# A recurrence with attention: a bf16 copy of the score for the maximum, and a new order of the mixing operations

## The chip, the cores and the metric

The kernel runs on 1 core of a Trainium2 chip. The metric is the device time of one execution in microseconds. The change lies in one stage of eight, a GRU with attention.

## What is computed

The program is eight stages on a tensor x of 2 batches, 512 positions and 128 features. The third stage, the one that is changed, normalises x, runs this recurrence over the 512 positions, and adds the result to x:

```python
def step(h, x_t):
    hid = jnp.broadcast_to(h[:, None, :], (Bn, Sn, Hn))
    combined = jnp.concatenate([hid, enc_hiddens], axis=2)
    score = jnp.tanh(jnp.einsum('bsk,kh->bsh', combined, W_att))
    score = jnp.einsum('bsh,h->bs', score, V_att[:, 0])
    attn = jax.nn.softmax(score, axis=-1)
    context = jnp.einsum('bs,bsh->bh', attn, enc_hiddens)
    inp = jnp.concatenate([x_t, context], axis=1)
    gz, gr, gh = jnp.split(inp @ Wi + b, 3, axis=1)
    rz, rr, rh = jnp.split(h @ Uh, 3, axis=1)
    z = jax.nn.sigmoid(gz + rz)
    r = jax.nn.sigmoid(gr + rr)
    hh = jnp.tanh(gh + r * rh)
    h_new = z * h + (1.0 - z) * hh
    return (h_new, h_new)
```

There are 77 encoder positions. Step t + 1 needs the h of step t, so the 512 steps cannot overlap within a batch. The two batches are independent of each other.

## The kernel before

Features lie on the 128 partitions. The two batches are two lanes, c = 0 and c = 1, and every tile has a column or a slice for each lane. All of it is in `gru_stage`. A preparation block first builds constants and the terms that do not depend on h: `encp` (the encoder's share of the attention), `encg` (the context's product with each gate's weights, for every encoder position) and `gx` (x's share of the gates). POOL makes `vrep` there, a 128 x 128 matrix whose every column is V_att, so that one matmul gives the score on all partitions at once.

The recurrence is one block in which each engine has its own written order; semaphores, counted by the helper `Steps`, join them. For one lane a step goes like this:

- TensorE, `attend` (L922): adds W_att times the change of h to the attention sum in PSUM. The sums live on in PSUM, so only the change `dh` is multiplied. Behind it come `recur` (L930) for gates r and z.
- ScalarE, `tanh` (L957): the tile `th`.
- TensorE, `scores` (L939): `vrep` times `th` in fp32; then `recur_candidate` (L934), which completes the gates in PSUM.
- VectorE, `top` (L996): the negated maximum `ntop` over the 77 scores.
- ScalarE, `exp` (L961): exp(score - maximum) with its sum `esum`, read out by a second instruction.
- VectorE, `mix`: the reciprocal of the sum (L1000); three weighings of `encg` by exp, each with an accumulator that a second instruction reads out (L987: r, z, and hm for the candidate); then `zr` (L991), the arguments of both gates, and `in` (L991 too, tile `g_hin`), the candidate's.
- ScalarE, `candidate`: tanh of half of zr (L966, tile `g_tzr`), from which the sigmoids follow, then the candidate itself (L969, tile `g_hh`), which reads `tzr` and `in`.
- POOL makes 1 - z (L1036, `omz`); VectorE, `update` (L1013), makes `dh`; POOL adds it to the history (L1040).

The engines take the lanes in turn. ScalarE's written order is tanh(0, t), candidate(1, t - 1), exp(0, t), tanh(1, t), candidate(0, t), exp(1, t). VectorE's is mix(1, t - 1), top(0, t), update(1, t - 1), mix(0, t), top(1, t), update(0, t). TensorE does all of lane 0's step, then all of lane 1's. Every 128 steps `fill` restarts the sums in PSUM.

Of the kernel before, what the change touches and what calls it, by code (L numbers as in the profile page):

```python
# [7 lines left out]
BF16 = mybir.dt.bfloat16  # L8
U8 = mybir.dt.uint8
ALU = mybir.AluOpType  # L10
ACT = mybir.ActivationFunctionType
AX = mybir.AxisListType.X
# [3 lines left out]
B, T, D, S = 2, 512, 128, 77  # L16
NT = B * T
P = 128
# [789 lines left out]
def gru_stage(k, w):  # L808

    nc, ps = k.nc, k.ps  # L810
    with ExitStack() as ctx:
        def sb(name, shape, dt=F32):
            return ctx.enter_context(nc.sbuf_tensor("g_" + name, shape, dt))
# [5 lines left out]
        zero = sb("zero", [P, 1])  # L819
        uhh = sb("uhh", [P, D])  # L820
        vrep = sb("vrep", [P, P])
        hist = sb("hist", [P, B, T + 1])
        dh = [sb(f"dh{i}", [P, B]) for i in range(2)]
        th, e = sb("th", [P, B, S]), sb("e", [P, B, S])
# [7 lines left out]

        with ExitStack() as pctx:
            pre = Steps(k, "gpre", 2, pe="encp c0 c1 c2 g0 g1 g2", dve="encp_s c0_s c1_s c2_s")
            ev = Steps(k, "gev", 1, dve="gx0 gx1 gx2", act="ax0 ax1 ax2", pool="h0 warm identb uhh vrep0 vrep1 zero")
            block = pctx.enter_context(nc.Block())

            @block.tensor
            def _(pe):
                for c in range(B):  # L840
                    nc.tensor.matmul(ps[:, 4 * c, 0:S], w["att_e"], k.ctxT[:, c], start=True, stop=True).then_inc(*pre.sem("encp", c))
                for g in range(3):
                    for c in range(B):
                        if g:
                            pe.wait_ge(*pre.at(f"c{g - 1}_s", c))
                        nc.tensor.matmul(ps[:, 4 * c + 1, 0:S], w["wic"][:, g * D:(g + 1) * D], k.ctxT[:, c],
                                         start=True, stop=True).then_inc(*pre.sem(f"c{g}", c))
                for g in range(3):
                    for c in range(B):
                        if g >= 2:  # L850
                            pe.wait_ge(*ev.at(("ax" if c else "gx") + str(g - 2)))
                        nc.tensor.matmul(ps[:, 4 * c + 2 + g % 2], w["wix"][:, g * D:(g + 1) * D], k.xn[:, c],
                                         start=True, stop=True).then_inc(*pre.sem(f"g{g}", c))
                pe.wait_ge(*pre.at("encp_s", 0))
                pe.wait_ge(*ev.at("identb"))
                for i in range(12):
                    nc.tensor.matmul(ps[:, 0], identb[:], warm[:], start=True, stop=True)

            @block.scalar
            def _(act):  # L860
                nc.scalar.preload_act_table(ACT.Tanh)
                for g in range(3):
                    act.wait_ge(*pre.at(f"g{g}", 1))
                    nc.scalar.activation(gx[:, 1, g], ps[:, 6 + g % 2], ACT.Identity, bias=w["bi"][:, g:g + 1])\
                        .then_inc(*ev.sem(f"ax{g}"))
                act.wait_ge(*ev.at("ax2"))

            @block.gpsimd
            def _(pool):
                nc.gpsimd.tensor_copy(hist[:, :, 0], k.cond[:]).then_inc(*ev.sem("h0"))  # L870
                nc.gpsimd.memset(warm[:], 1.0).then_inc(*ev.sem("warm"))
                nc.gpsimd.tensor_copy(identb[:], k.ident[:]).then_inc(*ev.sem("identb"))
                nc.gpsimd.tensor_scalar(uhh[:], w["uh"][:, 2 * D:3 * D], 0.5, None, ALU.mult).then_inc(*ev.sem("uhh"))
                for c in range(B):
                    nc.gpsimd.tensor_copy(vrep[:, 64 * c:64 * c + 64], w["v"].broadcast_to([P, 64])).then_inc(*ev.sem(f"vrep{c}"))
                pool.wait_ge(*ev.at("vrep1"))
                nc.gpsimd.memset(zero[:], 0.0).then_inc(*ev.sem("zero"))
                pool.wait_ge(*ev.at("zero"))

            @block.vector  # L880
            def _(dve):
                V = nc.vector
                for c in range(B):
                    dve.wait_ge(*pre.at("encp", c))
                    V.tensor_copy(encp[:, c], ps[:, 4 * c, 0:S]).then_inc(*pre.sem("encp_s", c))
                for g in range(3):
                    for c in range(B):
                        dve.wait_ge(*pre.at(f"c{g}", c))
                        V.tensor_copy(encg[:, g, c], ps[:, 4 * c + 1, 0:S]).then_inc(*pre.sem(f"c{g}_s", c))
                for g in range(3):  # L890
                    dve.wait_ge(*pre.at(f"g{g}", 0))
                    V.tensor_scalar(gx[:, 0, g], ps[:, 2 + g % 2], w["bi"][:, g:g + 1], None, ALU.add).then_inc(*ev.sem(f"gx{g}"))
                dve.wait_ge(*ev.at("gx2"))

        SPAN = P
        att = [ps[:, 4 * c, 0:S] for c in range(B)]
        score = [ps[:, 4 * c + 1, 0:S] for c in range(B)]

        gates = [ps[:, 4 * c + 2, 0:3 * SPAN].rearrange("p (g n) -> p g n", n=SPAN) for c in range(B)]
        plain = [ps[:, 4 * c + 2, 3 * SPAN:3 * SPAN + 1] for c in range(B)]  # L900

        st = Steps(k, "g", 2, pe="att score gates", act="tanh exp tzr cand",
                   dve="top sinv r z hm zr in dh", pool="omz h")
        summed = k.semaphore("g_summed")
        with nc.Block() as block:
            @block.tensor
            def _(pe):
# [28 lines left out]

                def scores(c, t):
                    pe.wait_ge(*st.at("tanh", c, t))
                    M(score[c], vrep[:], th[:, c], start=True, stop=True, skip_group_check=True).then_inc(*st.sem("score", c))  # L939

                for t in range(T):
# [9 lines left out]
            @block.scalar  # L951
            def _(act):
                A = nc.scalar.activation

                def tanh(c, t):
                    act.wait_ge(*st.at("att", c, t))
                    A(th[:, c], att[c], ACT.Tanh).then_inc(*st.sem("tanh", c))  # L957

                def exp(c, t):
                    act.wait_ge(*st.at("top", c, t))  # L960
                    A(e[:, c], score[c], ACT.Exp, bias=ntop[:, c:c + 1], accum_out=esum[:, c:c + 1])\  # L961
                        .then_inc(*st.sem("exp", c))

                def candidate(c, t):
                    act.wait_ge(*st.at("zr", c, t))
                    A(tzr[:, c], zr[:, c], ACT.Tanh, scale=0.5).then_inc(*st.sem("tzr", c))  # L966
                    act.wait_ge(*st.at("tzr", c, t))
                    act.wait_ge(*st.at("in", c, t))
                    A(hh[:, c:c + 1], plain[c], ACT.Tanh, bias=hin[:, c:c + 1], scale=tzr[:, c, 1:2])\  # L969
                        .then_inc(*st.sem("cand", c))  # L970

                for t in range(T):
                    tanh(0, t)
                    if t:
                        candidate(1, t - 1)
                    exp(0, t)
                    tanh(1, t)
                    candidate(0, t)
                    exp(1, t)
                candidate(1, T - 1)  # L980

            @block.vector
            def _(dve):
# [8 lines left out]
                        .then_inc(*st.sem(name, c))  # L992

                def top(c, t):
                    dve.wait_ge(*st.at("score", c, t))
                    V.tensor_reduce(ntop[:, c:c + 1], score[c], AX, ALU.max, negate=True).then_inc(*st.sem("top", c))  # L996

                def mix(c, t):
                    dve.wait_ge(*st.at("exp", c, t))
                    V.reciprocal(sinv[:, c:c + 1], esum[:, c:c + 1]).then_inc(*st.sem("sinv", c))  # L1000
                    weigh("r", 1, c)
                    weigh("z", 0, c)
                    weigh("hm", 2, c)
                    dve.wait_ge(*st.at("z", c, t))
                    dve.wait_ge(*st.at("gates", c, t))
                    fma("zr", c, zr[:, c], mac[:, c, 0:2], sinv[:, c:c + 1], gates[c][:, 0:2, t % SPAN])
                    dve.wait_ge(*st.at("hm", c, t))
                    fma("in", c, hin[:, c:c + 1], mac[:, c, 2:3], sinv[:, c:c + 1], gates[c][:, 2, t % SPAN:t % SPAN + 1])

                def update(c, t):  # L1010
                    dve.wait_ge(*st.at("cand", c, t))
                    dve.wait_ge(*st.at("omz", c, t))
                    V.scalar_tensor_tensor(out=dh[1 - t % 2][:, c:c + 1], in0=hh[:, c:c + 1], scalar=hist[:, c, t:t + 1],  # L1013
                                           in1=omz[:, c:c + 1], op0=ALU.subtract, op1=ALU.mult).then_inc(*st.sem("dh", c))

# [1601 lines left out]
```

## Time and profile before

| | |
|---|---|
| median of 3 runs | 4437.57 us (4436.25 to 4446.17) |
| the profiled execution | 4437.57 us, of which the profile's span is 4435.8 us |
| busy over the span | TensorE 84%, its weight loads 47%, VectorE 62%, ScalarE 52%, POOL 15% |
| first and last dh of the recurrence (VectorE, L1013) | 255.3 and 2136.3 us |

PE is TensorE's matmuls, PEld its weight loads, DVE is VectorE, ACT is ScalarE, POOL is GpSimd. A row of the timeline gives start, length, engine, line and operation; an idle time before it stands in brackets with what ended it. The recurrence fills 1881 us of the span, 1024 lane steps.

### The profile page before, as it was taken

Reading aid. Unit: us, or ns where it says so; the run is one execution under the profiler, and the core shown is the slowest. Engines: PE = TensorE matmul, PEld = TensorE weight load, DVE = VectorE, ACT = ScalarE, POOL = GpSimd, SP = SyncE. Lnnn points to the kernel's source line nnn. Section 1 sums busy time; section 2 is a strip of 40 time slices with the busy share of each in tenths; the row PEclk is TensorE's granted clock in tenths of the full one; section 3 lists DMA queues with packets and bytes.
Section 4 is the critical chain, followed back from the end, with each engine's and each line's share of the span. In section 5 each row is a group of like instructions: output and inputs, shape, how many; then the busy total and the mean of one; then the engine's idle time right before and its main releaser. Section 6 shows DMA issues by size and latency. Waiting matters only on the chain. (4 is left out here: it accounts for less than half of the span.)

```text
span 4435.8 us, 67916 instructions
## 1 busy us (share of the span) xinstructions
PE 3725.5 (84%) x19244; PEld 2085.3 (47%) x19244; DVE 2758.7 (62%) x13500; ACT 2299.3 (52%) x6560; POOL 656.7 (15%) x2307
## 2 busy tenths in 40 slices
PE   7888888888888888888899999678888888888768
PEld 2366666666666666666433334223333333333222
DVE  3457777777777777777534543556666666666534
ACT  5356666666666666666433334135555555555433
POOL 0322222222222222222320000310000000000002
PEclk9999999999999999999999999578888888888879
DMA  0100000000000000000110000011111111111000
GB/s 9 57 1 1 1 1 1 1 1 1 1 1 1 1 1 1 1 1 1 36 38 1 1 1 3 26 64 46 61 48 57 48 62 47 61 47 46 26 27 5
DMA packets 48773, 93.56 MB, mean 21 GB/s; under 512 B 11296, under 2 KB 31792, under 8 KB 48144
## 3 DMA queue, kind: packets, MB, share of 16 engines
q1 hardware_dynamic: 48400, 89.22, 6.2%
q8 instruction: 156, 2.56, 0.2%
q14 instruction: 217, 1.78, 0.1%
HBM read 72.88 MB, written 15.39 MB: 20 GB/s over the span
## 5 line engine op out<-in xcount | busy, mean ns | idle before, releaser
L2249 ACT ACTIVATE t_ex<-ps 128x1024 f32<-128x1024 f32 (+1 forms) x480 | 472.1, 1021 | 574.6 <-PE ps L2196 561.1
L922 PE MATMUL ps<-g_dh,w_p 128*128 128x77 f32 x2032 | 453.0, 304 | 353.1 <-DVE g_dh L1013 353.1
L930 PE MATMUL ps<-g_dh,w_p 128*128 128x128 f32 x4064 | 662.6, 285 | 0.0
L2344 DVE TENSOR_REDUCE t_ncol<-ps 128x1 f32<-128x512 f32 x768 | 486.4, 682 | 155.1 <-PE ps L2169 154.6
L922 PEld LDWEIGHTS ps<-g_dh,w_p 128*128 128x128 f32 x2032 | 302.1, 188 | 547.6 <-DVE g_dh L1013 547.6
L987 DVE SCALAR_TENSOR_TENSOR g_used<-g_encg,g_e 128x77 f32<-128x77 f32 x3072 | 550.0, 229 | 0.0
L930 PEld LDWEIGHTS ps<-g_dh,w_p 128*128 128x128 f32 x4064 | 535.1, 191 | 0.0
L939 PE MATMUL ps<-g_th,g_vrep 128*128 128x77 f32 x2048 | 453.9, 303 | 0.0
L957 ACT ACTIVATE g_th<-ps 128x77 f32<-128x77 f32 x1024 | 242.4, 237 | 384.3 <-PE ps L922 384.3
L934 PE MATMUL ps<-g_dh,g_uhh 128*128 128x129 f32 x2032 | 437.0, 297 | 0.0
L996 DVE TENSOR_REDUCE g_ntop<-ps 128x1 f32<-128x77 f32 x1024 | 243.0, 237 | 248.2 <-PE ps L939 196.8
L969 ACT ACTIVATE g_hh<-ps,g_hin,g_tzr 128x1 f32<-128x1 f32 x1024 | 360.0, 352 | 34.4
L2169 PE MATMUL ps<-t_kst,t_qst 96*128 96x512 bf16 x768 | 305.8, 463 | 76.7 <-DVE t_ncol L2344 58.4
L961 ACT ACTIVATE g_e<-ps,g_ntop 128x77 f32<-128x77 f32 x1024 | 333.9, 326 | 59.8 <-DVE g_ntop L996 11.1
L1036 POOL TENSOR_SCALAR g_omz<-g_tzr 128x1 f32<-128x1 f32 x1024 | 194.7, 190 | 1043.6 <-ACT g_tzr L966 1043.6
L966 ACT ACTIVATE g_tzr<-g_zr 128x2 f32<-128x2 f32 x1024 | 208.1, 203 | 219.2 <-DVE g_zr L991 163.8
L939 PEld LDWEIGHTS ps<-g_th,g_vrep 128*128 128x128 f32 x2048 | 304.6, 188 | 27.7
L934 PEld LDWEIGHTS ps<-g_dh,g_uhh 128*128 128x128 f32 x2032 | 308.5, 192 | 0.0
L1000 DVE RECIPROCAL g_sinv<-g_esum 128x1 f32<-128x1 f32 x1024 | 167.0, 163 | 205.7 <-ACT g_e L961 152.9
L1013 DVE SCALAR_TENSOR_TENSOR g_dh<-g_hh,g_hist,g_omz 128x1 f32<-128x1 f32 x1024 | 224.4, 219 | 83.7 <-ACT g_hh L969 60.9
L1040 POOL TENSOR_TENSOR g_hist<-g_hist,g_dh 128x1 f32<-128x1 f32 x1024 | 194.5, 190 | 465.4 <-DVE g_dh L1013 465.4
L987 DVE DVE_READ_ACCUMULATOR g_used<-g_encg,g_e 128x1 f32 x3072 | 251.9, 82 | 0.0
(483 smaller groups left out, 5482.3 us busy)
## 6 DMA issues: line engine op xcount, KB each, us to landing
t_qst<-t_turn_q SPq DMA_DIRECT2D x288, 96.0 KB
t_kst<-t_turn_k SPq DMA_DIRECT2D x144, 96.0 KB
t_turn_q<-t_part SPq DMA_DIRECT2D x24, 384.0 KB, 2.5
t_turn_k<-t_part SPq DMA_DIRECT2D x12, 384.0 KB, 3.3
t_wf<-in_t_wf SPq DMA_DIRECT2D x6, 514.5 KB, 5.6
m_experts<-in_experts SPq DMA_DIRECT2D x1, 3072.0 KB, 12.3
t_wa<-in_t_wa SPq DMA_DIRECT2D x6, 448.0 KB, 3.5
t_wx<-in_t_wx SPq DMA_DIRECT2D x6, 448.0 KB, 4.4
```

Of the source, the lines that this page charges most:

```text
L922: M(att[c], w["att_h"], moved(c, t, S), start=False, stop=True, skip_group_check=True).then_inc(*st.sem("att", c))
L930: return M(gates[c][:, g], w["uh"][:, g * D:(g + 1) * D], moved(c, t, SPAN), start=False, stop=False, skip_group_check=True)
L934: M(ps[:, 4 * c + 2, 2 * SPAN:3 * SPAN + 1], uhh[:], moved(c, t, SPAN + 1), start=False, stop=True, skip_group_check=True).then_inc(*st.se ...
L939: M(score[c], vrep[:], th[:, c], start=True, stop=True, skip_group_check=True).then_inc(*st.sem("score", c))
L957: A(th[:, c], att[c], ACT.Tanh).then_inc(*st.sem("tanh", c))
L961: A(e[:, c], score[c], ACT.Exp, bias=ntop[:, c:c + 1], accum_out=esum[:, c:c + 1])\
L969: A(hh[:, c:c + 1], plain[c], ACT.Tanh, bias=hin[:, c:c + 1], scale=tzr[:, c, 1:2])\
L987: V.scalar_tensor_tensor(out=used[:, c, g], in0=encg[:, g, c], scalar=1.0, in1=e[:, c], op0=ALU.mult, op1=ALU.mult, accum_out=mac[:, c, g: ...
L996: V.tensor_reduce(ntop[:, c:c + 1], score[c], AX, ALU.max, negate=True).then_inc(*st.sem("top", c))
L2169: M(ps[:, at], qst[0:SHIFT_ROW, c, h, t * P:(t + 1) * P], kst[0:SHIFT_ROW, c, h], start=True, stop=True)\
L2249: A(ex[0:kw, slot[pf, c, l, n]], ps[0:kw, at:at + 2], ACT.Exp, scale=SCALE).then_inc(*st.sem(f"{pf}e{n}", c))
L2344: V.tensor_reduce(ncol[:, c, n % TT, n // TT:n // TT + 1], ps[:, at], AX, ALU.max, negate=True)\
```

## The change

There are three edits, all in the recurrence, and one constant for them.

1. `scores` issues one more matmul ahead of the fp32 one. It reads the upper halves of the fp32 words of `th` as bf16 and `vrepb`, a bf16 copy of `vrep` that POOL makes in the preparation, and writes its own bank, `rough`. `top` takes the maximum of `rough` in place of `score`. `exp` still reads the fp32 score; it now waits for the score and for the maximum. The softmax divides the shift out again.
2. In `mix`, `zr` is issued before the weighing hm and not behind it. hm and `in` follow.
3. Order of waits: `candidate` waits for `in` before it waits for `tzr`; `update` waits for the history's h of the step before, then for `omz`, then for the candidate.

```diff
--- before.py
+++ after.py
@@ -819,6 +819,7 @@
         zero = sb("zero", [P, 1])
         uhh = sb("uhh", [P, D])
         vrep = sb("vrep", [P, P])
+        vrepb = sb("vrepb", [P, P], BF16)
         hist = sb("hist", [P, B, T + 1])
         dh = [sb(f"dh{i}", [P, B]) for i in range(2)]
         th, e = sb("th", [P, B, S]), sb("e", [P, B, S])
@@ -832,7 +833,7 @@
 
         with ExitStack() as pctx:
             pre = Steps(k, "gpre", 2, pe="encp c0 c1 c2 g0 g1 g2", dve="encp_s c0_s c1_s c2_s")
-            ev = Steps(k, "gev", 1, dve="gx0 gx1 gx2", act="ax0 ax1 ax2", pool="h0 warm identb uhh vrep0 vrep1 zero")
+            ev = Steps(k, "gev", 1, dve="gx0 gx1 gx2", act="ax0 ax1 ax2", pool="h0 warm identb uhh vrep0 vrep1 vrepb zero")
             block = pctx.enter_context(nc.Block())
 
             @block.tensor
@@ -874,6 +875,7 @@
                 for c in range(B):
                     nc.gpsimd.tensor_copy(vrep[:, 64 * c:64 * c + 64], w["v"].broadcast_to([P, 64])).then_inc(*ev.sem(f"vrep{c}"))
                 pool.wait_ge(*ev.at("vrep1"))
+                nc.gpsimd.tensor_copy(vrepb[:], vrep[:]).then_inc(*ev.sem("vrepb"))
                 nc.gpsimd.memset(zero[:], 0.0).then_inc(*ev.sem("zero"))
                 pool.wait_ge(*ev.at("zero"))
 
@@ -895,12 +897,14 @@
         SPAN = P
         att = [ps[:, 4 * c, 0:S] for c in range(B)]
         score = [ps[:, 4 * c + 1, 0:S] for c in range(B)]
+        rough = [ps[:, 4 * c + 3, 0:S] for c in range(B)]
+        upper = [th[:, c].bitcast(BF16).rearrange("p (s h) -> p s h", h=2)[:, :, 1] for c in range(B)]
 
         gates = [ps[:, 4 * c + 2, 0:3 * SPAN].rearrange("p (g n) -> p g n", n=SPAN) for c in range(B)]
         plain = [ps[:, 4 * c + 2, 3 * SPAN:3 * SPAN + 1] for c in range(B)]
 
-        st = Steps(k, "g", 2, pe="att score gates", act="tanh exp tzr cand",
-                   dve="top sinv r z hm zr in dh", pool="omz h")
+        st = Steps(k, "g", 2, pe="att rough score gates", act="tanh exp tzr cand",
+                   dve="top sinv r z zr hm in dh", pool="omz h")
         summed = k.semaphore("g_summed")
         with nc.Block() as block:
             @block.tensor
@@ -936,6 +940,7 @@
 
                 def scores(c, t):
                     pe.wait_ge(*st.at("tanh", c, t))
+                    M(rough[c], vrepb[:], upper[c], start=True, stop=True, skip_group_check=True).then_inc(*st.sem("rough", c))
                     M(score[c], vrep[:], th[:, c], start=True, stop=True, skip_group_check=True).then_inc(*st.sem("score", c))
 
                 for t in range(T):
@@ -957,6 +962,7 @@
                     A(th[:, c], att[c], ACT.Tanh).then_inc(*st.sem("tanh", c))
 
                 def exp(c, t):
+                    act.wait_ge(*st.at("score", c, t))
                     act.wait_ge(*st.at("top", c, t))
                     A(e[:, c], score[c], ACT.Exp, bias=ntop[:, c:c + 1], accum_out=esum[:, c:c + 1])\
                         .then_inc(*st.sem("exp", c))
@@ -964,8 +970,8 @@
                 def candidate(c, t):
                     act.wait_ge(*st.at("zr", c, t))
                     A(tzr[:, c], zr[:, c], ACT.Tanh, scale=0.5).then_inc(*st.sem("tzr", c))
+                    act.wait_ge(*st.at("in", c, t))
                     act.wait_ge(*st.at("tzr", c, t))
-                    act.wait_ge(*st.at("in", c, t))
                     A(hh[:, c:c + 1], plain[c], ACT.Tanh, bias=hin[:, c:c + 1], scale=tzr[:, c, 1:2])\
                         .then_inc(*st.sem("cand", c))
 
@@ -992,24 +998,26 @@
                         .then_inc(*st.sem(name, c))
 
                 def top(c, t):
-                    dve.wait_ge(*st.at("score", c, t))
-                    V.tensor_reduce(ntop[:, c:c + 1], score[c], AX, ALU.max, negate=True).then_inc(*st.sem("top", c))
+                    dve.wait_ge(*st.at("rough", c, t))
+                    V.tensor_reduce(ntop[:, c:c + 1], rough[c], AX, ALU.max, negate=True).then_inc(*st.sem("top", c))
 
                 def mix(c, t):
                     dve.wait_ge(*st.at("exp", c, t))
                     V.reciprocal(sinv[:, c:c + 1], esum[:, c:c + 1]).then_inc(*st.sem("sinv", c))
                     weigh("r", 1, c)
                     weigh("z", 0, c)
+                    dve.wait_ge(*st.at("gates", c, t))
+                    dve.wait_ge(*st.at("z", c, t))
+                    fma("zr", c, zr[:, c], mac[:, c, 0:2], sinv[:, c:c + 1], gates[c][:, 0:2, t % SPAN])
                     weigh("hm", 2, c)
-                    dve.wait_ge(*st.at("z", c, t))
-                    dve.wait_ge(*st.at("gates", c, t))
-                    fma("zr", c, zr[:, c], mac[:, c, 0:2], sinv[:, c:c + 1], gates[c][:, 0:2, t % SPAN])
                     dve.wait_ge(*st.at("hm", c, t))
                     fma("in", c, hin[:, c:c + 1], mac[:, c, 2:3], sinv[:, c:c + 1], gates[c][:, 2, t % SPAN:t % SPAN + 1])
 
                 def update(c, t):
+                    if t:
+                        dve.wait_ge(*st.at("h", c, t - 1))
+                    dve.wait_ge(*st.at("omz", c, t))
                     dve.wait_ge(*st.at("cand", c, t))
-                    dve.wait_ge(*st.at("omz", c, t))
                     V.scalar_tensor_tensor(out=dh[1 - t % 2][:, c:c + 1], in0=hh[:, c:c + 1], scalar=hist[:, c, t:t + 1],
                                            in1=omz[:, c:c + 1], op0=ALU.subtract, op1=ALU.mult).then_inc(*st.sem("dh", c))
```

## Rows read from the trace of the kernel before

**Rows 1.** Table by stretch, inside the recurrence: busy us and count of each engine, clock.
```profile
500.00:1000.00 500.00, 405.24 (x2739) 345.79 (x2737) 358.17 (x2989) 315.62 (x1360) 103.23 (x544) 1.00 0.01 1
```

**Rows 2.** Timeline: start, length (us), engine, line, operation; one step, both lanes.
```profile
1001.56 0.45 PE L922 MATMUL ps<-g_dh,w_p 128*128 128x77 f32 x2 [0.25 <-DVE g_dh L1013]
...
1002.04 0.24 ACT L957 ACTIVATE g_th<-ps 128x77 f32<-128x77 f32 x1 [0.27 <-PE ps L922]
...
1002.33 0.45 PE L939 MATMUL ps<-g_th,g_vrep 128*128 128x77 f32 x2
...
1002.82 0.24 DVE L996 TENSOR_REDUCE g_ntop<-ps 128x1 f32<-128x77 f32 x1
1002.83 0.35 ACT L969 ACTIVATE g_hh<-ps,g_hin,g_tzr 128x1 f32<-128x1 f32 x1
...
1003.09 0.33 ACT L961 ACTIVATE g_e<-ps,g_ntop 128x77 f32<-128x77 f32 x1
...
1003.31 0.19 ACT L961 ACTIVATION_READ_ACCUMULATOR g_e<-ps,g_ntop 128x1 f32 x1
...
1003.53 0.16 DVE L1000 RECIPROCAL g_sinv<-g_esum 128x1 f32<-128x1 f32 x1
1003.62 0.22 DVE L987 SCALAR_TENSOR_TENSOR g_used<-g_encg,g_e 128x77 f32<-128x77 f32 x1
...
1003.76 0.23 DVE L987 SCALAR_TENSOR_TENSOR g_used<-g_encg,g_e 128x77 f32<-128x77 f32 x1
...
1003.92 0.08 DVE L987 DVE_READ_ACCUMULATOR g_used<-g_encg,g_e 128x1 f32 x1
...
1004.08 0.08 DVE L987 DVE_READ_ACCUMULATOR g_used<-g_encg,g_e 128x1 f32 x1
1004.08 0.21 DVE L991 SCALAR_TENSOR_TENSOR g_zr<-g_mac,g_sinv,ps 128x2 f32<-128x2 f32 x1
1004.21 0.21 DVE L991 SCALAR_TENSOR_TENSOR g_hin<-g_mac,g_sinv,ps 128x1 f32<-128x1 f32 x1
...
1004.32 0.20 ACT L966 ACTIVATE g_tzr<-g_zr 128x2 f32<-128x2 f32 x1
...
1004.56 0.35 ACT L969 ACTIVATE g_hh<-ps,g_hin,g_tzr 128x1 f32<-128x1 f32 x1
...
1004.94 0.22 DVE L1013 SCALAR_TENSOR_TENSOR g_dh<-g_hh,g_hist,g_omz 128x1 f32<-128x1 f32 x1
1005.01 0.33 ACT L961 ACTIVATE g_e<-ps,g_ntop 128x77 f32<-128x77 f32 x1
...
1005.22 0.45 PE L922 MATMUL ps<-g_dh,w_p 128*128 128x77 f32 x2 [0.25 <-DVE g_dh L1013]
```

**Rows 3.** Timeline of ScalarE late in the recurrence.
```profile
1890.44 0.35 ACT L969 ACTIVATE g_hh<-ps,g_hin,g_tzr 128x1 f32<-128x1 f32 x1
1890.69 0.32 ACT L961 ACTIVATE g_e<-ps,g_ntop 128x77 f32<-128x77 f32 x1
```

**Rows 4.** One line (L2178): bf16 matmuls of 77 columns; ns min/median/max.
```profile
L2178 PEld LDWEIGHTS ps<-t_kxt,t_qst x768: 102/143/146, 3016.9 to 4226.3; 96*128 96x128 bf16 x192
L2178 PE MATMUL ps<-t_kxt,t_qst x768: 222/263/267, 3016.9 to 4226.4; 96*128 96x77 bf16 x192
```

**Rows 5.** Timeline of VectorE, first stage: two operations, the second depends on the first.
```profile
23.31 0.15 DVE L454 TENSOR_TENSOR s_cs<-s_cs,s_c 77x1 f32<-77x1 f32 x1
23.50 0.15 DVE L456 CAST s_c<-s_cs 77x1 bf16<-77x1 f32 x1
```

**Rows 6.** Same timeline: a pointer-operand operation (L445) and the next one behind it.
```profile
20.81 0.29 DVE L445 TENSOR_SCALAR s_kk<-ps,s_gs 128x77 f32<-128x77 f32 x1
21.02 0.23 DVE L444 COPY s_kraw<-ps 128x77 f32<-128x77 f32 x1
```

**Rows 7.** Timeline: POOL's last preparation, then TensorE's first matmul of the recurrence.
```profile
238.82 0.10 POOL L877 MEMSET g_zero<- 128x1 f32 x1
...
250.68 0.30 PEld L919 LDWEIGHTS ps<-g_encp,ident 128*128 128x128 f32 x2 [0.85 <-issue]
```

## The prediction

> **What bounds the kernel now.** I read the page first, then the stretch table, then the timeline of a few steps inside the recurrence, and last single lines for prices that the recurrence does not show.
>
> The stretch table says that no engine is full in the recurrence: in 500 us TensorE's matmuls are busy 405 us, VectorE 358 us, ScalarE 316 us, at granted clock 1.00, which is the 2.4 GHz level [rows 1]. So the step is bound by latency, and the timeline must say by which chain. Follow one batch lane [rows 2], from one attention matmul (L922, 1001.56) to the next of the same lane (1005.22): attention to tanh 0.48, to the score matmul 0.29, to the maximum 0.49, to exp 0.27, to the reciprocal 0.44, to zr 0.55, to the tanh of the gates (tzr) 0.24, to the candidate 0.24, to dh 0.38, to the next attention 0.28. Sum 3.66 us, the whole period: nothing in it is queueing. With 512 steps, 0.01 us of the period is 5.1 us of the kernel.
>
> There is a second cycle, between the lanes. ScalarE's order is written out: tanh(o), gates and candidate(c), exp(o), where o is the other lane. The candidate at 1002.83 belongs to one lane and the exp at 1003.09 to the other [rows 2]: 0.26 apart. In another stretch they are 0.25 apart (1890.44 and 1890.69), while the candidate lasts 0.35 [rows 3]. So exp starts before the candidate has ended; this looks like ScalarE's closest spacing. From exp to the candidate of the same lane it is 1.47 us (1003.09 to 1004.56). Candidate(c) to exp(o) to candidate(o) to exp(c) is a closed cycle, and it asks for a period of at least 2 x (1.47 + 0.25) = 3.44. It is 0.22 below the lane's 3.66 and does not bind; it only fixes how close the lanes sit (exp to exp 1.92 one way, so 1.74 the other [rows 2]).
>
> **The rough score.** The change puts a bf16 matmul ahead of the fp32 one and lets the maximum read it, so the maximum runs beside the fp32 score. Before, tanh to exp is 0.29 + 0.49 + 0.27 = 1.05. After, exp needs the later of two things. One is the maximum: the nearest bf16 matmul of 77 columns takes 0.222 to 0.267 [rows 4], a hop of 0.04 (score matmuls start 1002.33, last 0.45, maximum at 1002.82), then 0.27: at most 0.58 behind rough's start. The other is the fp32 score, pushed back by rough's weight load, 0.10 at its shortest [rows 4], plus the 0.49: 0.59. So 0.29 + 0.59 = 0.88, a gain of 0.17. Bounds: 0.22 if the push is 0.05, 0.12 if the load takes 0.146 [rows 4]. TensorE idles a fifth of the stretch [rows 1] and takes 0.2 us more per step without moving the next lane. That the shift of the softmax is a rounded maximum changes no instruction behind it.
>
> **VectorE's new order in mix.** Now: reciprocal, three weighings (r, z, hm), zr, in. New: reciprocal, r, z, zr, hm, in. The step that matters is what becomes of "in", for the candidate waits for both tzr and in.
> Where zr goes: z's accumulator is read 0.39 behind the reciprocal (1003.92) and takes 0.08 [rows 2]; VectorE then has to see its own semaphore. Two dependent small operations show that price: 23.31 to 23.50 with a length of 0.15, so 0.04 [rows 5]. zr starts 0.51 behind the reciprocal instead of 0.55. Taking a 0.16 us weighing out of its way gives only 0.04, as the stall on z eats the rest; bounds 0.03 and 0.05, and behind the stalled zr stand hm, in, the other lane's maximum and dh.
> Where in goes: hm starts a spacing s behind zr, its accumulator is read 0.16 later, for 0.08, and the semaphore takes 0.04. Before, in stood 0.13 behind zr. For s the trace has two neighbours: a scale operation with a pointer operand lasts 0.29 and frees the engine after 0.21 [rows 6], 0.08 less; zr lasts 0.21, giving 0.13. The reciprocal lasts 0.16 and is followed after 0.09 [rows 2], so 0.08 is the low bound. in followed zr by 0.13, so 0.13 is the high one. I take 0.13, since zr has a pointer operand too. Then in = zr + 0.13 + 0.16 + 0.08 + 0.04 = zr + 0.41, and the candidate 0.24 behind in (0.21 long plus the 0.03 hop that zr to tzr shows [rows 2]) = zr + 0.65. It was zr + 0.48. in had 0.11 to spare; it is now late by 0.17, and zr's 0.04 comes off.
> Exp to candidate becomes 0.44 + 0.51 + 0.65 = 1.60, from 1.47.
>
> **The two cycles after.** Lane: 3.66 - 0.17 + 0.13 = 3.62. Between the lanes: 2 x (1.60 + 0.25) = 3.70. The second now binds: the rough score's gain goes into exp(o) waiting behind a late candidate(c) on ScalarE. Period 3.70, plus 0.04, times 512 = plus 20 us. The profiled execution is the median itself, 4437.57 us around a span of 4435.8, so 4438 + 20 = **4458 us**.
> ScalarE's spacing is the term with most leverage. By the Trainium skill ("ScalarE: Activation LUTs", What ACT_TABLE_LOAD costs) back-to-back activations overlap by about 93 ns. The row shows 0.10 (0.35 less 0.25), so the trace nearly agrees; by the page's figure the spacing would be 0.26, the period 3.72 and the time about 4469 (an estimate).
>
> **The other edits.** The wait order in candidate and update, the wait of exp for score and that of dh for h: before, candidate stood behind two waits and followed tzr by 0.24 against a length of 0.20, a hop of 0.04, and dh behind two waits followed the candidate by 0.38 against 0.35 [rows 2]. Single waits show 0.03 to 0.04. So an extra wait costs 0 to 0.01, and I take 0; on dh it would lie on the lane's cycle, which has 0.08 to spare. h of the step before is nearly a whole step old by then. The copy that makes vrepb runs on POOL, which is done at 238.9, while the recurrence starts at 250.68 [rows 7]; uncovered it would be a few tenths of a us, once.
>
> **Rivals.**
> (a) hm follows zr at 0.08. Exp to candidate is 1.55, the lanes' cycle 3.60, the lane's 3.57: period 3.60, **4407 us, faster**. For it: the reciprocal is followed that fast [rows 2]. Against: the pointer row [rows 6]. It decides at s = 0.11, where the period is 3.66 again.
> (b) ScalarE's floor is below 0.25: the lane's own cycle binds, 3.62, **4417 us**, from a spacing of 0.21 on. For it: nothing closer is seen, but nothing ever asked for it. Against: 0.25 recurs, and exp then shortens to 0.32 as if packed behind [rows 3].
> (c) The change does what it seems meant to: in is not late. Exp to candidate 0.44 + 0.51 + 0.24 + 0.24 = 1.43, the lane 3.66 - 0.17 - 0.04 = 3.45: **about 4330 us**. It needs hm's accumulator 0.17 us sooner than any row gives.
> (d) hm is held until zr has finished: s = 0.21, cycle 3.86, **about 4540 us**. Against: the weighings, 0.22 to 0.23 long, start 0.16 apart [rows 2].
> The rule behind (d) is in the Trainium skill ("VectorE: DVE Perf Modes", The DRAIN you can't avoid): the next operation does not start until the pipe is empty, except where it is not held. The rows speak for the exception.
> (e) The terms cancel, s between 0.10 and 0.12: within 0.2% of 4438.
>
> **Chances.** Forecast 0.50 (own range 4445 to 4475), (a) 0.14, (b) 0.12, (c) 0.04, (d) and smaller extra waits 0.08, (e) 0.12. One measurement of this kernel cannot tell under 0.2%, 9 us. Faster 0.30, same 0.12, slower 0.58. The range has to reach (a) and (b) below and some extra waits above: 4395 to 4490, leaving out (c), most of (d) and a tail of (a).
>
> **What would show it.** The maximum starts about 0.3 behind tanh's end and is done before the fp32 score or with it; zr is 0.51 behind the reciprocal; in is about 0.41 behind zr and ends just ahead of the candidate; tzr ends 0.2 ahead of it; every exp, in both lanes, starts 0.25 behind the other lane's candidate; exp to exp 1.85 both ways in place of 1.92 and 1.74. I am wrong if in follows zr by 0.36, if exp comes closer than 0.25 to the candidate, or if exp is released by the score or the maximum.

## The result and the profile after: slower, by six times what was forecast

The changed kernel takes 4558.36 us (median of 4, 4556.88 to 4564.08) against 4436.91 for the kernel before in the same comparison: 1.0274 times as long, 95% interval 1.0255 to 1.0293. That is 121 us more; 20 were forecast, and the time lies above the range (4395 to 4490). The profiled execution of the changed kernel has a span of 4553.4 us, 117.6 more than before.

All of it lies in the recurrence. These are VectorE's `dh` instructions (one per lane step; the two times are the first and the last start), as a row of the tile `g_dh`:

```profile
L1021 DVE SCALAR_TENSOR_TENSOR g_dh<-g_hh,g_hist,g_omz x1024: 208/219/222, 257.5 to 2260.0; 128x1 f32<-128x1 f32 x171
```

From first to last it is 2002.5 us, where it was 1881.0 before, so 121.5 us more. The stretch table has the granted clock at 1.00, its 2.4 GHz level, as in [rows 1], and every engine but POOL and VectorE less busy:

```profile
500.00:1000.00 500.00, 387.66 (x2828) 332.08 (x2829) 358.54 (x2811) 280.36 (x1277) 109.65 (x511) 1.00 0.01 1
```

The timeline of the changed kernel, both lanes (the columns of [rows 2]; L943 is the rough matmul, L975 the candidate, L967 exp, L1006 the reciprocal, L993 the weighings, L997 zr and in, L1002 the maximum, L1021 dh):

```profile
1002.67 0.35 ACT L975 ACTIVATE g_hh<-ps,g_hin,g_tzr 128x1 f32<-128x1 f32 x1 [0.21 <-DVE g_hin L997]
1002.92 0.32 ACT L967 ACTIVATE g_e<-ps,g_ntop 128x77 f32<-128x77 f32 x1
...
1003.36 0.16 DVE L1006 RECIPROCAL g_sinv<-g_esum 128x1 f32<-128x1 f32 x1
...
1003.74 0.08 DVE L993 DVE_READ_ACCUMULATOR g_used<-g_encg,g_e 128x1 f32 x1
...
1003.94 0.22 DVE L997 SCALAR_TENSOR_TENSOR g_zr<-g_mac,g_sinv,ps 128x2 f32<-128x2 f32 x1
1004.07 0.23 DVE L993 SCALAR_TENSOR_TENSOR g_used<-g_encg,g_e 128x77 f32<-128x77 f32 x1
1004.19 0.20 ACT L972 ACTIVATE g_tzr<-g_zr 128x2 f32<-128x2 f32 x1
...
1004.21 0.21 PE L943 MATMUL ps<-g_th,g_vrepb 128*128 128x77 bf16 x1
...
1004.23 0.08 DVE L993 DVE_READ_ACCUMULATOR g_used<-g_encg,g_e 128x1 f32 x1
...
1004.35 0.21 DVE L997 SCALAR_TENSOR_TENSOR g_hin<-g_mac,g_sinv,ps 128x1 f32<-128x1 f32 x1
...
1004.48 0.23 DVE L1002 TENSOR_REDUCE g_ntop<-ps 128x1 f32<-128x77 f32 x1
...
1004.60 0.35 ACT L975 ACTIVATE g_hh<-ps,g_hin,g_tzr 128x1 f32<-128x1 f32 x1 [0.20 <-DVE g_hin L997]
1004.85 0.32 ACT L967 ACTIVATE g_e<-ps,g_ntop 128x77 f32<-128x77 f32 x1
...
1005.09 0.22 DVE L1021 SCALAR_TENSOR_TENSOR g_dh<-g_hh,g_hist,g_omz 128x1 f32<-128x1 f32 x1 [0.38 <-ACT g_hh L975]
```

Read one lane from its exp at 1002.92. The reciprocal follows after 0.44, zr after another 0.58, in 0.41 behind zr, the candidate (1004.60) 0.25 behind in. Exp to candidate is 1.68, where it was 1.47. The other lane's exp starts at 1004.85, 0.25 behind that candidate, and the exp at 1002.92 stood 0.25 behind the candidate at 1002.67. So the cycle over both lanes closes exactly: 1.68 + 0.25 = 1.93 from exp to exp, in both directions, where it was 1.92 and 1.74. The usual period is 3.86 us. tzr (1004.19) was ready 0.2 ahead of the candidate, and the maximum (1004.48) ended 0.14 ahead of the exp that reads it: neither releases anything.

Two hops are longer than anything in [rows 2]. z's accumulator has been read at 1003.82, and zr starts at 1003.94: 0.12, where the later pair (hm read at 1004.31, in at 1004.35) shows the forecast 0.04. And dh comes 0.49 behind its candidate (1004.60 to 1005.09), where it was 0.38. Ahead of zr the diff has an edit that the list of the change does not name: the waits for z and for gates have changed places, and z now stands second.

The rest is in steps that are longer than usual. By the median interval between two dh of one lane the stage would take 3.66 x 512 and 3.86 x 512: 102 us more. By first and last dh it is 121.5. The difference is in long steps: the total less the median for each of the 511.5 steps between first and last dh is 9 us before and 28 us after (to about 2 us, since the median is read to 0.01).

Part of it can be read off. The three restarts of the sums make about 7 us of it in both kernels. In the changed kernel the granted clock falls to 0.50, the 1.2 GHz level, in six stretches of 3.4 us inside the recurrence, where the kernel before has none. By the intervals between dh each makes the steps around it longer by about 1 us, 5 to 7 us in all. One of them as a row of the stretch table, and the exp in it, which waits for the fp32 score:

```profile
741.80:745.20 3.40, 3.40 (x17) 3.34 (x18) 2.02 (x18) 1.49 (x7) 0.50 (x3) 0.50 0.00 0
```

```profile
743.76 0.33 ACT L967 ACTIVATE g_e<-ps,g_ntop 128x77 f32<-128x77 f32 x1 [0.61 <-PE ps L944]
```

The rest, some 15 us where before had 2, are steps longer by 0.1 to 0.35 that come back at the same places every 64 to 65 steps.

### The profile page after: what moved, and what is told of

The parts are those of the page before. It is cut to its first block and busy times, and to the rows that moved or that the text cites. A ratio compares the mean times of both kernels' runs of the same rounds, so it can differ in the third digit from the quotient of the medians.

```text
span 4553.4 us, 70928 instructions
## 1 busy us (share of the span) xinstructions
PE 3742.8 (82%) x20207; PEld 2115.2 (46%) x20268; DVE 2845.1 (62%) x13500; ACT 2234.7 (49%) x6560; POOL 707.3 (16%) x2308
## 5 line engine op out<-in xcount | busy, mean ns | idle before, releaser
L993 DVE SCALAR_TENSOR_TENSOR g_used<-g_encg,g_e 128x77 f32<-128x77 f32 x3072 | 626.4, 229 | 1.9 <-issue 1.4
L1021 DVE SCALAR_TENSOR_TENSOR g_dh<-g_hh,g_hist,g_omz 128x1 f32<-128x1 f32 x1024 | 224.3, 219 | 386.1 <-ACT g_hh L975 385.7
L975 ACT ACTIVATE g_hh<-ps,g_hin,g_tzr 128x1 f32<-128x1 f32 x1024 | 359.9, 351 | 213.7 <-DVE g_hin L997 213.4
L944 PE MATMUL ps<-g_th,g_vrep 128*128 128x77 f32 x2048 | 437.1, 295 | 0.0
L1048 POOL TENSOR_TENSOR g_hist<-g_hist,g_dh 128x1 f32<-128x1 f32 x1024 | 244.8, 239 | 751.5 <-DVE g_dh L1021 751.5
L967 ACT ACTIVATE g_e<-ps,g_ntop 128x77 f32<-128x77 f32 x1024 | 325.0, 317 | 12.0 <-DVE g_ntop L1002 7.4
L944 PEld LDWEIGHTS ps<-g_th,g_vrep 128*128 128x128 f32 x2048 | 321.6, 197 | 0.8
L997 DVE SCALAR_TENSOR_TENSOR g_zr<-g_mac,g_sinv,ps 128x2 f32<-128x2 f32 x1024 | 222.1, 217 | 120.6 <-DVE g_used L993 3.8
L993 DVE DVE_READ_ACCUMULATOR g_used<-g_encg,g_e 128x1 f32 x3072 | 251.8, 82 | 0.5
L1002 DVE TENSOR_REDUCE g_ntop<-ps 128x1 f32<-128x77 f32 x1024 | 236.9, 231 | 15.4 <-PE ps L943 15.3
L997 DVE SCALAR_TENSOR_TENSOR g_hin<-g_mac,g_sinv,ps 128x1 f32<-128x1 f32 x1024 | 220.3, 215 | 37.0
```

Source lines behind the costliest of these rows:

```text
L993: V.scalar_tensor_tensor(out=used[:, c, g], in0=encg[:, g, c], scalar=1.0, in1=e[:, c], op0=ALU.mult, op1=ALU.mult, accum_out=mac[:, c, g: ...
L997: V.scalar_tensor_tensor(out=out, in0=a, scalar=scalar, in1=b, op0=ALU.mult, op1=ALU.add)\
L1048: nc.gpsimd.tensor_tensor(hist[:, c, t + 1:t + 2], hist[:, c, t:t + 1], dh[1 - t % 2][:, c:c + 1], ALU.add)\
```

## The experiments

In the program that the build makes of these kernels, an instruction carries one wait. It is the one that is written first. The others become instructions of their own ahead of it. I call the two "carried" and "apart". The traces show no wait as such; what the runs test is the written order. In the changed kernel the event that comes last is apart in three places: z before zr, the candidate before dh, top before exp. In the kernel before it was carried in each place that has more than one wait. That gave theory W: a late wait that stands apart costs time of its own. The rival was that z's result needs 0.12 us whatever the order is. The kernel before was measured anew beside the runs of each group; it took 4440 us there, for 4437 beside the changed kernel.

### Repairing the changed kernel: e1, e2, e9 (before: 4440 us)

`e1_z_rides`: the wait for z carried by zr.
```diff
-                    dve.wait_ge(*st.at("gates", c, t))
                     dve.wait_ge(*st.at("z", c, t))
+                    dve.wait_ge(*st.at("gates", c, t))
```


> The changed kernel, only with the wait for z written ahead of the wait for gates before zr. In the built program the first wait that is written is carried by the instruction itself and the others become instructions of their own ahead of it, so here the late one (z) is carried. Theory W (a late wait that stands as its own instruction on VectorE costs 0.08 to 0.11 us more than a carried one): zr comes 0.04 behind the end of z's accumulator read in place of 0.12, exp to candidate falls from 1.68 to 1.60, the cycle over both lanes gives a period of 3.70 in place of 3.86, and the time falls by about 82 us to some 4476. Rival R (z's result simply takes 0.12 to be seen, whatever the order): zr stays at 0.12 and the time at 4558.

Measured 4485.68 us, 1.0104 (1.0089 to 1.0119) times the kernel before: 73 us less than the changed kernel. Its timeline, z's read and what follows:

```profile
1303.13 0.09 DVE L993 DVE_READ_ACCUMULATOR g_used<-g_encg,g_e 128x1 f32 x1
1303.26 0.22 DVE L997 SCALAR_TENSOR_TENSOR g_zr<-g_mac,g_sinv,ps 128x2 f32<-128x2 f32 x1
...
1303.92 0.35 ACT L975 ACTIVATE g_hh<-ps,g_hin,g_tzr 128x1 f32<-128x1 f32 x1 [0.21 <-DVE g_hin L997]
...
1304.41 0.22 DVE L1021 SCALAR_TENSOR_TENSOR g_dh<-g_hh,g_hist,g_omz 128x1 f32<-128x1 f32 x1 [0.34 <-ACT g_hh L975]
```

z's accumulator is read at 1303.22 and zr starts at 1303.26: 0.04. Theory W holds and the rival falls. But the median period is 3.73 and not 3.70. dh is still 0.49 late here (1303.92 to 1304.41), so the lane's own cycle has grown to just above the other: exp to candidate 1.61, to dh 0.49, to attention 0.28, to tanh 0.48, to the maximum 0.54, to exp 0.33, in all 3.73 by the medians of the recurrence.

`e2_all_late_ride`: e1 with dh and exp repaired too. The wait for h, which the kernel before does not have, goes as well.
```diff
-                    act.wait_ge(*st.at("score", c, t))
                     act.wait_ge(*st.at("top", c, t))
+                    act.wait_ge(*st.at("score", c, t))
...
-                    if t:
-                        dve.wait_ge(*st.at("h", c, t - 1))
-                    dve.wait_ge(*st.at("omz", c, t))
                     dve.wait_ge(*st.at("cand", c, t))
+                    dve.wait_ge(*st.at("omz", c, t))
```


> As e1, and the late wait is carried in two more places: update waits for the candidate first, then omz, without the wait for h; exp waits for top first, then score. Theory W with the two cycles: dh comes 0.38 behind the candidate in place of 0.49, but that shortens only the lane's own cycle (3.69 to 3.58); the cycle over both lanes still asks 3.70, so the time is that of e1, about 4476, within 10 us. Rival (the lane's own cycle binds after all): another 40 to 55 us less, about 4425.

Measured 4460.22 us, 1.0045 (1.0028 to 1.0061). It lies 25 us below e1, outside the 10 that I allowed, and 35 above the rival's figure of 4425.

```profile
1304.43 0.35 ACT L975 ACTIVATE g_hh<-ps,g_hin,g_tzr 128x1 f32<-128x1 f32 x1 [0.21 <-DVE g_hin L997]
1304.68 0.32 ACT L967 ACTIVATE g_e<-ps,g_ntop 128x77 f32<-128x77 f32 x1
1304.81 0.22 DVE L1019 SCALAR_TENSOR_TENSOR g_dh<-g_hh,g_hist,g_omz 128x1 f32<-128x1 f32 x1 [0.27 <-ACT g_hh L975]
```

dh is back at 0.38, exp stands 0.25 behind the other lane's candidate, and the median period is 3.70, the figure of the forecast. Between e1 and e2 the median explains 0.03 x 512 = 15 us; the rest is fewer long steps (19 us of them in e1, 11 in e2).

`e9_z_apart_only`: e2 with z apart again, so only the other two repaired. The lines are those of e2's diff.

> The changed kernel with update and exp repaired (candidate and top carried, no wait for h) and zr left as the change has it, z apart. If the cycle over both lanes is what binds and the late wait of zr its missed term: exp to candidate stays 1.68, the typical period 2 x (1.68 + 0.25) = 3.86, the time within 20 us of the changed kernel's 4558. Rival (the lane's own cycle binds in the changed kernel, so that dh 0.11 sooner counts): 50 us or more below it.

Measured 4552.62 us, 1.0259 (1.0243 to 1.0274).

```profile
1301.32 0.08 DVE L993 DVE_READ_ACCUMULATOR g_used<-g_encg,g_e 128x1 f32 x1
...
1301.51 0.22 DVE L997 SCALAR_TENSOR_TENSOR g_zr<-g_mac,g_sinv,ps 128x2 f32<-128x2 f32 x1
...
1302.17 0.35 ACT L975 ACTIVATE g_hh<-ps,g_hin,g_tzr 128x1 f32<-128x1 f32 x1 [0.21 <-DVE g_hin L997]
1302.42 0.32 ACT L967 ACTIVATE g_e<-ps,g_ntop 128x77 f32<-128x77 f32 x1
1302.56 0.22 DVE L1019 SCALAR_TENSOR_TENSOR g_dh<-g_hh,g_hist,g_omz 128x1 f32<-128x1 f32 x1 [0.27 <-ACT g_hh L975]
```

zr is 0.11 behind the end of z's read; dh is at 0.39 behind the candidate and gains nothing for it. The medians of the changed kernel and of this one are 3.86 and 3.87. While zr is late the cycle over both lanes binds alone. The repairs on the lane's own cycle are worth at most the 6 us between the two times, which the two intervals do not separate.

### The parts alone, on the kernel before: e5 to e8 (before: 4440 us)

`e5_mix_alone`: zr before hm, every late wait carried.
```diff
                     weigh("z", 0, c)
-                    weigh("hm", 2, c)
                     dve.wait_ge(*st.at("z", c, t))
                     dve.wait_ge(*st.at("gates", c, t))
                     fma("zr", c, zr[:, c], ...
+                    weigh("hm", 2, c)
...
-                    act.wait_ge(*st.at("tzr", c, t))
                     act.wait_ge(*st.at("in", c, t))
+                    act.wait_ge(*st.at("tzr", c, t))
```


> The kernel before with the new order of mix alone (zr before hm), z carried by zr and in carried by the candidate, no rough score. Exp to candidate 1.60; the lane's own cycle 3.66 + 0.13 = 3.79, the cycle over both lanes 3.70; the lane's binds, the time rises by 67 us to about 4504. Rival (in was not what the candidate waited for): zr comes 0.04 earlier, 4417.

Measured 4508.03 us, 1.0154 (1.0139 to 1.0169), for 4504 expected. The timeline has reciprocal to zr 0.50, zr to in 0.41, in to candidate 0.25:

```profile
1301.89 0.16 DVE L1000 RECIPROCAL g_sinv<-g_esum 128x1 f32<-128x1 f32 x1 [0.17 <-ACT g_e L961]
...
1302.27 0.08 DVE L987 DVE_READ_ACCUMULATOR g_used<-g_encg,g_e 128x1 f32 x1
1302.39 0.22 DVE L991 SCALAR_TENSOR_TENSOR g_zr<-g_mac,g_sinv,ps 128x2 f32<-128x2 f32 x1
...
1302.80 0.21 DVE L991 SCALAR_TENSOR_TENSOR g_hin<-g_mac,g_sinv,ps 128x1 f32<-128x1 f32 x1
...
1303.05 0.35 ACT L969 ACTIVATE g_hh<-ps,g_hin,g_tzr 128x1 f32<-128x1 f32 x1 [0.20 <-DVE g_hin L991]
```

The new order is a loss by itself: zr comes 0.04 sooner, and the candidate, 1.16 behind the reciprocal where it was 1.03, comes 0.13 later.

`e6_update_alone` and `e7_cand_apart`: only the waits of update.
```diff
 e6
+                    if t:
+                        dve.wait_ge(*st.at("h", c, t - 1))
+                    dve.wait_ge(*st.at("omz", c, t))
                     dve.wait_ge(*st.at("cand", c, t))
-                    dve.wait_ge(*st.at("omz", c, t))
 e7
-                    dve.wait_ge(*st.at("cand", c, t))
                     dve.wait_ge(*st.at("omz", c, t))
+                    dve.wait_ge(*st.at("cand", c, t))
```


> The kernel before with the change's waits of update alone: h, omz, candidate. In the built program h is carried and the two others, the late candidate among them, are one instruction of their own. Theory W: dh comes 0.49 behind the candidate in place of 0.38, all of it on the lane's own cycle, which binds here: period 3.77, 56 us more, about 4493. Rival (the lag was due to something else in the changed kernel): 4437.

> The kernel before with the two old waits of update swapped: omz carried, the candidate apart; no wait for h. If the place of the late wait is the cause: the same 4493 as with all three waits. If the extra wait for h is the cause: 4437.

Measured: e6 4488.15 us, 1.0119 (1.0103 to 1.0134); e7 4473.59 us, 1.0081 (1.0064 to 1.0098). Candidate and dh of e6, then of e7:

```profile
1303.62 0.35 ACT L969 ACTIVATE g_hh<-ps,g_hin,g_tzr 128x1 f32<-128x1 f32 x1
...
1304.10 0.22 DVE L1015 SCALAR_TENSOR_TENSOR g_dh<-g_hh,g_hist,g_omz 128x1 f32<-128x1 f32 x1 [0.27 <-ACT g_hh L969]
```

```profile
1302.86 0.35 ACT L969 ACTIVATE g_hh<-ps,g_hin,g_tzr 128x1 f32<-128x1 f32 x1
...
1303.31 0.22 DVE L1013 SCALAR_TENSOR_TENSOR g_dh<-g_hh,g_hist,g_omz 128x1 f32<-128x1 f32 x1 [0.23 <-ACT g_hh L969]
```

dh is 0.48 behind the candidate in e6 and 0.45 in e7, for 0.38 in [rows 2]. 0.10 x 512 = 51 us and 0.07 x 512 = 36, for 48 and 34 measured. So swapping two waits without adding one costs 34 us here, and the third wait another 15; my expectation had put all of it on the swap.

`e8_tzr_apart`: only the two waits of candidate swapped (the last lines of e5's diff).

> The kernel before with the two waits of candidate swapped, as in the change: in carried, tzr (here the later one) apart, on ScalarE. Theory W with the same price on ScalarE: tzr to candidate 0.34 in place of 0.24, period 3.76, about 4488. Rival (only VectorE charges for it): 4437.

Measured 4457.14 us, 1.0044 (1.0028 to 1.0060). tzr and the candidate:

```profile
1302.74 0.20 ACT L966 ACTIVATE g_tzr<-g_zr 128x2 f32<-128x2 f32 x1 [0.25 <-DVE g_zr L991]
...
1303.04 0.35 ACT L969 ACTIVATE g_hh<-ps,g_hin,g_tzr 128x1 f32<-128x1 f32 x1
```

0.30 in place of 0.24: ScalarE charges too, 0.06 and not the 0.10 that I had carried over from VectorE. From first to last dh the recurrence is 29.7 us longer, as 0.06 x 512 = 31 asks. The whole kernel is only 17 longer: the rest of the program, which the edit does not touch, took 2547 us in this profile and 2555 in that of the kernel before. It differs by up to 12 us among the profiles of these kernels, so a period read from the trace is the surer figure for a small price.

### The rough score: e3, e4, e10 (before: 4440 us)

`e3_rough_alone`: the rough matmul and nothing else of the change; exp waits for top, then score.
```diff
+                    M(rough[c], vrepb[:], upper[c], start=True, stop=True, skip_group_check=True).then_inc(*st.sem("rough", c))
...
-                    V.tensor_reduce(ntop[:, c:c + 1], score[c], AX, ...
+                    V.tensor_reduce(ntop[:, c:c + 1], rough[c], AX, ...
```


> The kernel before with the rough score alone: old order of mix, old waits, exp waits for top (carried) and score. My reading of the two cycles: exp to candidate is 1.47 again, the cycle over both lanes asks 3.44, the lane's own 3.66 - 0.17 = 3.49; the time falls by 87 us to about 4350. Rival (the rough score is worth nothing, because the other lane's candidate or TensorE holds exp): 4437.

Measured 4344.49 us, 0.9783 (0.9768 to 0.9798), faster than both kernels; 4350 was expected.

```profile
1305.02 0.21 PE L943 MATMUL ps<-g_th,g_vrepb 128*128 128x77 bf16 x1
...
1305.06 0.42 PE L944 MATMUL ps<-g_th,g_vrep 128*128 128x77 f32 x2
...
1305.27 0.24 DVE L1002 TENSOR_REDUCE g_ntop<-ps 128x1 f32<-128x77 f32 x1
1305.31 0.35 ACT L975 ACTIVATE g_hh<-ps,g_hin,g_tzr 128x1 f32<-128x1 f32 x1
...
1305.59 0.33 ACT L967 ACTIVATE g_e<-ps,g_ntop 128x77 f32<-128x77 f32 x1
```

The maximum starts 0.25 behind the rough matmul, and exp 0.32 behind the maximum, 0.05 more than the 0.27 of [rows 2]. It stands 0.28 behind the candidate. Tanh to exp is 0.85, for 1.05 before: 0.20 gained where 0.17 was forecast. That makes the lane's own cycle 3.66 - 0.20 = 3.46, and the median period is 3.47. The cycle over both lanes asks 3.44 by the sum, so more off the lane's cycle would gain little.

`e4_rough_top_apart`: e3 with exp's waits as the change has them.

> As e3, but exp waits for score first and top second, as in the change, so that the later one, top, is an instruction of its own, on ScalarE. Theory W with the same price on ScalarE as on VectorE (0.1): the lane's cycle is 3.59 and the time about 4401, 50 us over e3. Rival (ScalarE does not charge for it, or score is the later one): the time of e3.

Measured 4357.46 us, 0.9815 (0.9800 to 0.9831): 13 us over e3, not 50. Its period is 3.49. The price on ScalarE is 0.06 by e8, but the period grows by 0.02 alone. Exp of e3 already stands 0.05 later behind the maximum than in [rows 2]. That something else held it there, so that the price is hidden behind it, would fit, but no run shows it.

`e10_rough_unused`: the rough matmul issued, its result read by nobody (top reads the fp32 score).

> The kernel before with the bf16 matmul issued ahead of the fp32 one, its result read by nobody; top reads the fp32 score again. The price of the extra matmul by itself. My prediction had it push the fp32 score back by 0.10 (a weight load), which lies on the lane's own cycle: plus 51 us, 4491. What the changed kernel's rows suggest (the rough matmul starts 0.04 ahead of the fp32 one): 0.01 to 0.04, plus 5 to 20 us, 4445 to 4460.

Measured 4447.84 us, 1.0019 (1.0007 to 1.0031): 8 us.

```profile
1303.61 0.24 ACT L962 ACTIVATE g_th<-ps 128x77 f32<-128x77 f32 x1 [0.43 <-PE ps L926]
...
1303.91 0.21 PE L943 MATMUL ps<-g_th,g_vrepb 128*128 128x77 bf16 x1
...
1303.94 0.42 PE L944 MATMUL ps<-g_th,g_vrep 128*128 128x77 f32 x2
...
1304.41 0.24 DVE L1001 TENSOR_REDUCE g_ntop<-ps 128x1 f32<-128x77 f32 x1 [0.31 <-PE ps L944]
```

Tanh to maximum is 0.80 for 0.78 in [rows 2]. The fp32 matmul starts 0.03 behind the rough one. The prediction had priced this push at 0.10, a whole weight load; it is 0.02.

### Without the maximum: e11 (before: 4440 us)

```diff
-                    act.wait_ge(*st.at("top", c, t))
-                    A(e[:, c], score[c], ACT.Exp, bias=ntop[:, c:c + 1], accum_out=esum[:, c:c + 1])\
+                    act.wait_ge(*st.at("score", c, t))
+                    A(e[:, c], score[c], ACT.Exp, accum_out=esum[:, c:c + 1])\
```
The function `top`, its calls and its step go too.

> The kernel before without the maximum: exp reads the score with no shift (the score is a sum of V_att times tanh, so its size is bounded by the sum of the sizes of V_att, and the division takes any shift out). No rough matmul, no reduction. Tanh to exp 0.29 + 0.48 in place of 1.05, and exp without a pointer operand should give its sum about 0.09 sooner: lane 3.29, the cycle over both lanes 2 x (1.38 + 0.25) = 3.26; about 4250. Rival (ScalarE's spacing behind the candidate grows, or the exp is no shorter): 2 x (1.47 + 0.25) = 3.44, about 4330, no better than the rough score alone.

Measured 4263.09 us, 0.9607 (0.9593 to 0.9622), the fastest of all, for 4250 expected.

```profile
1302.18 0.35 ACT L969 ACTIVATE g_hh<-ps,g_hin,g_tzr 128x1 f32<-128x1 f32 x1
...
1302.43 0.23 ACT L961 ACTIVATE g_e<-ps 128x77 f32<-128x77 f32 x1
1302.55 0.20 ACT L961 ACTIVATION_READ_ACCUMULATOR g_e<-ps 128x1 f32 x1
...
1302.78 0.16 DVE L996 RECIPROCAL g_sinv<-g_esum 128x1 f32<-128x1 f32 x1
...
1303.61 0.44 PE L939 MATMUL ps<-g_th,g_vrep 128*128 128x77 f32 x2
1303.81 0.35 ACT L969 ACTIVATE g_hh<-ps,g_hin,g_tzr 128x1 f32<-128x1 f32 x1
...
1304.09 0.24 ACT L961 ACTIVATE g_e<-ps 128x77 f32<-128x77 f32 x1
```

Exp without the pointer operand lasts 0.23 in place of 0.33 and its accumulator read starts 0.12 behind it in place of 0.22, so exp to candidate is 1.38. It stands 0.25 and 0.28 behind the candidates, and the median period is 3.32 for 3.29 by the sum. Its exponent has no shift any more: that is safe only while the sum of the sizes of V_att stays far from where exp overflows, which the reference does not promise.

## Why the prediction was wrong, step by step

- **Which cycle binds: right.** The cycle over both lanes through ScalarE's written order binds in the changed kernel. exp is 0.25 behind the other lane's candidate in the usual step, in both lanes. e9 has that cycle alone (3.87), e5 the lane's own (3.79 expected and measured).
- **The order of mix costs more than it gives: right, and right in size.** in is 0.41 behind zr (1003.94 to 1004.35), hm 0.13 behind zr. e5 has both by themselves and came out within 4 us.
- **ScalarE's closest spacing 0.25: right**, to 0.01. Rival (b), a closer spacing, is out: in the changed kernel exp had nothing else to wait for and came no nearer.
- **The rough score: right in effect, too dear in its price.** tanh to exp fell to 0.85 in e3 (0.88 forecast), and e3's 96 us are what the change threw away (87 by the sum). The push on the fp32 score was 0.02 and not 0.10.
- **"So an extra wait costs 0 to 0.01, and I take 0": this step failed.** I read the hops of two instructions with two waits in [rows 2], found them as short as those with one, and concluded that the wait order is free. But in both, the late event was the carried wait. What the change does is put the late event apart, and the rows of before hold no such case on this path. The prediction lists the waits of candidate, update and exp, but not the swap of z and gates ahead of zr, and that was the dear one. The price is 0.07 to 0.11 on VectorE and 0.06 on ScalarE. In the change it lies on zr, in the binding cycle, twice per period: 0.08 x 2 x 512 = 82 us, of which e1 gave back 73. dh's 0.11 (0.49 against 0.38) lies on the lane's own cycle, which comes to 3.82 with it (1.68 + 0.49 + 0.27 + 0.48 + 0.56 + 0.34), under the 3.86, and counts only once zr is repaired.
- **zr 0.51 behind the reciprocal: wrong in the same way.** I had worked out VectorE's view of its own semaphore as 0.04 from a pair with one wait [rows 5]. It is 0.04 where the wait is carried (in; e1's zr) and 0.12 where it is apart.
- With every late wait carried (e2), the period is 3.70 and the time 4460: the prediction's sum holds once the cost that it put at nothing is out of the kernel. The 121 us are then the 20 that were forecast, 82 for zr and 19 in long steps, which the prediction did not have either.
- **Rival (d) has the period of 3.86, and its agreement is luck.** It had hm held until zr has finished, 0.21 behind it. hm starts 0.13 behind zr, as forecast; the 0.08 lies ahead of zr. None of the three signs of being wrong that the prediction names came about in the usual step: what came is zr 0.58 behind the reciprocal in place of 0.51.
- **The range** went to 4490, 32 us above the forecast. By the prediction's own sums 0.01 on zr is worth 10 us, since zr lies twice in the binding cycle, so the range had room for 0.03 there, less than one hop of 0.04. No row of before priced the edit, and the range should have been wide enough for that.

Not settled: the part of the long steps that is neither a restart nor the clock. The long steps cost 9 us in the kernel before, 28 in the changed one, 19 in e1, 17 in e9, 11 in e2, 14 in e3 and 7 in e11. The low clock is a part of it in the changed kernel and in e9, which has five such stretches, and no part in e1 and e2, which have none; what sets it off is open. Late waits apart do not lengthen steps by themselves: in e6, e7 and e8, where the lane's own cycle binds, the long steps cost 9 to 11. What the engine does during the 0.06 to 0.11 is not shown either, only that it is bound to which wait is written first.

## What to carry to other kernels

Before pricing a reordering, write down for each instruction with several waits which event comes last and whether the instruction carries that wait; here the order of two lines that wait was worth up to 73 us of 4558. Two lanes that share in-order engines have a second cycle (other lane's instruction, closest spacing, back again); sum it beside the lane's own chain, since it decides how much of a saving is left. And moving an instruction ahead of work that had filled its stall gains only the stall's end (0.04 here), while all that was moved behind pays in full (0.17).

## What the runs showed of the hardware

- A late wait apart costs 0.07 (two waits, e7) and 0.10 us (three waits, e6) on VectorE, 0.06 on ScalarE (e8); carried, the hop is 0.03 to 0.04 on both. The Trainium skill ("VectorE: DVE Perf Modes", The DRAIN you can't avoid) has eight copies with a semaphore after each take as long as with one after the last. For the small operations here a wait on VectorE's own result is not free even when it is carried: in starts 0.04 past the end of the read that it needs, where r's weighing, which has no wait, starts 0.09 behind a reciprocal of 0.16 [rows 2].
- The granted clock is not the same in two orders of the same recurrence: six stretches of 3.4 us at the 1.2 GHz level in the changed kernel, none in the kernel before. In the one from 741.80 exp comes 0.95 behind the candidate (742.81 to 743.76) where 0.25 is usual.
- A bf16 matmul of 77 columns ahead of an fp32 one delays its result by 0.02 us (e10: tanh to maximum 0.80 for 0.78), although the bf16 weight load lasts 0.10.
- Dropping one pointer operand shortens an exp of 77 elements from 0.33 to 0.23 us and lets its accumulator be read 0.10 sooner (e11). The Trainium skill ("ScalarE: Activation LUTs", What ACT_TABLE_LOAD costs) has about 93 ns for each pointer operand, and the trace agrees.
